# Degree counts in the bucket-rank loop, and node ranks by same-node sums on TensorE

## The diff under test

- The loop that counted edges per node is gone. The bucket loop makes the one-hot rows of `dst_b` (`hot_b`) as well, and 13 matmuls a group add the counts into a PSUM bank that is kept through the loop.
- The node ranks find the edges of one node in a column by TensorE: two matmuls per column add the products of the one-hots of the row (`turned_b`) and of the tile (`turned_a`), ScalarE takes Relu(x - 1), VectorE masks the earlier edges, and 13 matmuls with a column of ones sum them. The bucket ranks did it so already, with one matmul per column.
- The start of each key is looked up by two bf16 matmuls (high and low part) for each column in place of one f32 matmul.
- The broadcast rows are the destination's row on 128 partitions and its tile on 25, both bf16, in place of the row and the f32 node number on 128 partitions; the array of node numbers (`dst_key`) is no longer made.
- In both loops the sums of the column's earlier edges go to the bank of the look-ups, ahead of the signal `s_found`.

```diff
-            @each(dve, EI)
-            def _(i):
-                for k in range(2):
-                    if later(i):
-                        dve.wait_ge(s_cnt[k], i)
-                    one_hots(bass.ds((i * 2 + k) * EG, EG), k)
-
-            dve.wait_ge(s_deg, 1)
+            nc.vector.memset(S.type_col[SPARE:P], 0).then_inc(s_zero, 1)
+
             nc.vector.tensor_scalar(S.dinv[:], ps_deg[:, 0:NT], 1.0, None, ALU.add).then_inc(s_sum, 1)
...
             def prepare(g, k, n):
                 one_hots(bass.ds(g * EG, EG), k)
                 dve.wait_ge(s_row[k], (n + 1) * 32)
-                nc.vector.tensor_scalar(hot_t[k], low_row[:, k, :], S.iota_part[:, 0:1], None, ALU.is_equal).then_inc(s_turned, 1)
-                nc.vector.tensor_scalar(key[:, k], S.dst_node[:, bass.ds(g * EG, EG)], 1.0, None, ALU.mult).then_inc(s_key, 1)
-                dve.wait_ge(s_key, g + 1)
-                for c in range(EG):
-                    ins = nc.vector.scalar_tensor_tensor(out=same[:, c, :], in0=key_row[:, k, c * P:(c + 1) * P], scalar=key[:, k, c:c + 1],
-                                                         in1=after[:], op0=ALU.is_equal, op1=ALU.mult, accum_out=ahead[:, k, c:c + 1])
-                ins.then_inc(s_free[k], 1)
+                if later(n):
+                    dve.wait_ge(s_found, g - 1)
+                nc.vector.tensor_scalar(turned_a[:, k, :], high_row[:, k, :], S.iota_part[0:NT, 0:1], None, ALU.is_equal)
+                nc.vector.tensor_scalar(turned_b[:, k, :], low_row[:, k, :], S.iota_part[:, 0:1], None, ALU.is_equal).then_inc(s_turned, 1)
 
             prepare(0, 0, 0)
 
@@ -469,18 +459,25 @@
                     nc.vector.tensor_copy(begun[:, 0, :], begun[:, EG, :]).then_inc(s_carry, 1)
                     dve.wait_ge(s_carry, g + 1)
                     dve.wait_ge(s_prefix, g + 1)
-                    nc.vector.tensor_tensor(begun[:, 1:HC, :], ps_h[:, NT:HC * NT].rearrange("p (c h) -> p c h", h=NT),
+                    nc.vector.tensor_tensor(begun[:, 1:HC, :], ps_h[:, 0:EG * NT].rearrange("p (c h) -> p c h", h=NT),
                                             over(begun[:, 0, :], EG), ALU.add).then_inc(s_begun, 1)
-                    dve.wait_ge(s_free[k], i + 1)
+                    dve.wait_ge(s_begun, g + 1)
+                    nc.vector.tensor_copy(parts[:, 0], begun[:, 0:EG, :]).then_inc(s_parts, 1)
+                    dve.wait_ge(s_parts, g * 2 + 1)
+                    nc.vector.tensor_tensor(parts[:, 1], begun[:, 0:EG, :], parts[:, 0], ALU.subtract).then_inc(s_parts, 1)
                     if not (last_ and k):
                         prepare(g + 1, 1 - k, i + k)
+                    dve.wait_ge(s_pair, g + 1)
+                    if later(g):
+                        dve.wait_ge(s_found, g)
+                    nc.vector.tensor_tensor(pair_before, pair, over(before[:], EG), ALU.mult).then_inc(s_masked, 1)
                     dve.wait_ge(s_found, g + 1)
                     nc.vector.tensor_tensor(picked[:], ps_l[:, 0:EG * NT].rearrange("p (c h) -> p c h", h=NT), hot_a[:, k],
                                             ALU.mult).then_inc(s_picked, 1)
                     dve.wait_ge(s_picked, g + 1)
                     nc.vector.tensor_reduce(base[:], picked[:], AX_X, ALU.add).then_inc(s_base, 1)
                     dve.wait_ge(s_base, g + 1)
-                    nc.vector.tensor_tensor(place[:, bass.ds(g * EG, EG)], base[:], ahead[:, k], ALU.add).then_inc(s_rank, 1)
+                    nc.vector.tensor_tensor(place[:, bass.ds(g * EG, EG)], base[:], ps_a, ALU.add).then_inc(s_rank, 1)
...
-            @each(act, EI)
-            def _(i):
+            def load(g, k):
+                at = bass.ds(g * W, W)
+                act.dma_start(low_row[:, k, :], low_of[at].partition_broadcast(P)).then_inc(s_row[k], 16)
+                act.dma_start(high_row[:, k, :], high_of[at].partition_broadcast(NT)).then_inc(s_row[k], 16)
+
+            load(0, 0)
+            load(1, 1)
+
+            @both_ends(act, EI)
+            def _(i, first_, last_):
                 for k in range(2):
-                    if later(i):
-                        act.wait_ge(s_free[k], i)
-                    at = bass.ds((i * 2 + k) * W, W)
-                    act.dma_start(low_row[:, k, :], low_of[at].partition_broadcast(P)).then_inc(s_row[k], 16)
-                    act.dma_start(key_row[:, k, :], key_of[at].partition_broadcast(P)).then_inc(s_row[k], 16)
+                    g = i * 2 + k
+                    act.wait_ge(s_turned, g + 1)
+                    if not last_:
+                        load(g + 2, k)
+                    act.wait_ge(s_same, g + 1)
+                    if later(g):
+                        act.wait_ge(s_masked, g)
+                    nc.scalar.activation(pair.rearrange("p c e -> p (c e)"), ps_same.rearrange("p b e -> p (b e)")[:, 0:W], ACT.Relu,
+                                         bias=less[:, 0:1]).then_inc(s_pair, 1)
...
-            pe.wait_ge(s_zero, 1)
-
-            nc.tensor.matmul(ps_deg[:, 0:NT], zeros[:], zeros[:, 0:NT], start=True, stop=False, skip_group_check=True)
-
-            @each(pe, EI)
-            def _(i):
-                for k in range(2):
-                    pe.wait_ge(s_hots[k], i + 1)
-                    for c in range(EG):
-                        mm = nc.tensor.matmul(ps_deg[:, 0:NT], hot_b[:, k, c, :], hot_a[:, k, c, :],
-                                              start=False, stop=False, skip_group_check=True)
-                    mm.then_inc(s_cnt[k], 1)
-            nc.tensor.matmul(ps_deg[:, 0:NT], zeros[:], zeros[:, 0:NT], start=False, stop=True, skip_group_check=True).then_inc(s_deg, 1)
...
-            @each(pe, EI)
-            def _(i):
+            @both_ends(pe, EI)
+            def _(i, first_, last_):
                 for k in range(2):
                     g = i * 2 + k
-                    pe.wait_ge(s_hots[k], EI + i + 1)
+                    pe.wait_ge(s_turned, g + 1)
+
+                    if later(g):
+                        pe.wait_ge(s_pair, g)
+                    for b in range(4):
+                        for c in range(min(4, EG - b * 4)):
+                            at = slice((b * 4 + c) * P, (b * 4 + c + 1) * P)
+                            out = ps_same[:, b, c * P:(c + 1) * P]
+                            nc.tensor.matmul(out, turned_b[:, k, at], turned_b[:, k, at], start=True, stop=False)
+                            mm = nc.tensor.matmul(out, turned_a[:, k, at], turned_a[:, k, at], start=False, stop=True)
+                    mm.then_inc(s_same, 1)
+                    pe.wait_ge(s_hots, g + 1)
 
                     if later(g):
                         pe.wait_ge(s_begun, g)
                     for c in range(EG):
-                        n = EG - c
-                        mm = nc.tensor.matmul(ps_h[:, (c + 1) * NT:HC * NT], hot_b[:, k, c, :],
-                                              over(hot_a[:, k, c, :], n), start=(c == 0), stop=(c == EG - 1), skip_group_check=True)
+                        mm = nc.tensor.matmul(ps_h[:, c * NT:EG * NT], hot_b[:, k, c, :], over(hot_a[:, k, c, :], EG - c),
+                                              start=(c == 0), stop=(c == EG - 1), skip_group_check=True)
                     mm.then_inc(s_prefix, 1)
-                    pe.wait_ge(s_turned, g + 1)
-                    pe.wait_ge(s_begun, g + 1)
+                    pe.wait_ge(s_parts, g * 2 + 2)
 
                     if later(g):
-                        pe.wait_ge(s_picked, g)
+                        pe.wait_ge(s_rank, g)
                     for c in range(EG):
-                        mm = nc.tensor.matmul(ps_l[:, c * NT:(c + 1) * NT], hot_t[k][:, c * P:(c + 1) * P], begun[:, c, :],
-                                              start=True, stop=True)
+                        for z in range(2):
+                            mm = nc.tensor.matmul(ps_l[:, c * NT:(c + 1) * NT], turned_b[:, k, c * P:(c + 1) * P], parts[:, z, c, :],
+                                                  start=(z == 0), stop=(z == 1))
+                    pe.wait_ge(s_masked, g + 1)
+                    for c in range(EG):
+                        mm = nc.tensor.matmul(ps_a[:, c:c + 1], pair_before[:, c, :], one[:], start=True, stop=True)
                     mm.then_inc(s_found, 1)
 
...
+        ph.raw = S.raw[:].rearrange("p f c -> p (f c)").bitcast(BF16)
+        hot_b = ph.hot_b = ph.raw[:, 0:2 * W].rearrange("p (k c e) -> p k c e", k=2, e=P)
...
             def prepare(g, k, n):
                 cols = bass.ds(g * EG, EG)
+                nc.vector.tensor_tensor(hot_b[:, k], over(S.iota_row[:], EG), wide(S.dst_b[:, cols], P), ALU.is_equal)
                 nc.vector.tensor_tensor(hot_s[:, k], over(S.iota_row[:, 0:NT], EG), wide(S.src_a[:, cols], NT), ALU.is_equal)
...
-                        dve.wait_ge(s_ahead, g)
+                        dve.wait_ge(s_found, g)
```

(74 more changed lines are left out.)

## The computation

```python
edge_index = jnp.stack([src, dst])
...
rows, cols = edge_index[0], edge_index[1]
...
msgs = coefs[:, None] * inlayer[cols]
out = jax.ops.segment_sum(msgs, rows, num_segments=N)
...
deg = jax.ops.segment_sum(ones, col, num_segments=n)      # GCN: edges per node, and one for the loop
dinv = jnp.where(deg > 0, jax.lax.rsqrt(deg), jnp.zeros_like(deg))
```

## Where the time went without the edit

| | before |
|---|---|
| time, median of 3 runs | 10237.93 us (10235.07 to 10242.89) |
| profiled execution: time, span | 10235.12 us, 10233.2 us |
| bucket ranks (VectorE) | about 303 to 792 us |
| count of the edges of each node | 790 to 934 us |
| node ranks | 946 to 1519 us |
| scatters (GpSimd), first start to last end | 309.7 to 1586.4 us |
| start of the next phase | 1594 us |
| scatters started in 790 to 934 us; mean time from start to start | 66; 2.2 us |
| scatters started after 1518.6 us; time from start to start | 1.26 us each |
| TensorE clock granted, 250 to 1600 us | 0.50 (1.2 GHz) |

### Profiler output for the unedited kernel

The page is one execution under the profiler, slowest core; times in us unless marked ns, Lnnn a source line. Parts: engine busy times, 40 slices in busy tenths (PEclk is TensorE's granted clock), DMA queues, the critical chain, the costliest instruction groups (busy, mean ns, idle before and its releaser), DMA issues. The chain is left out here.

```text
span 10233.2 us, 150720 instructions
## 1 busy us (share of the span) xinstructions
PE 5615.6 (55%) x40227; PEld 4694.5 (46%) x40228; DVE 6079.7 (59%) x14393; ACT 2108.5 (21%) x4116; POOL 5198.0 (51%) x5010
## 2 busy tenths in 40 slices
PE   2564872333334444376433338667776496677754
PEld 1443771111113444366333328446665494466644
DVE  6669985777775554500344442467776524677756
ACT  0120003555551000000000000333332003333320
POOL 0688776777304777400377750057775000577750
PEclk6555555555555655588755559766666797666667
DMA  4001442222221222254321120754443207544431
GB/s 144 21 23 54 142 122 53 70 70 70 76 66 54 77 77 77 52 153 132 105 51 51 51 52 6 298 200 123 123 123 88 34 0 323 182 124 123 124 84 20
DMA packets 775787, 976.42 MB, mean 95 GB/s; under 512 B 230819, under 2 KB 589788, under 8 KB 749508
## 3 DMA queue, kind: packets, MB, share of 16 engines
q0 software_dynamic: 186880, 336.04, 13.2%
q1 hardware_dynamic: 290422, 415.17, 12.0%
q10 hardware_dynamic: 298318, 223.32, 7.5%
HBM read 639.97 MB, written 329.94 MB: 95 GB/s over the span
## 5 line engine op out<-in xcount | busy, mean ns | idle before, releaser
L1346 POOL DMA_INDIRECT att_ring<-kv_rows,rec_d x1664 | 1718.7, 1033 | 1969.3 <-issue 1153.4
L1792 PE MATMUL sum_o<-sum_ring,sum_hot 128*128 128x129 f32 (+1 forms) x3328 | 776.2, 427 | 1245.7 <-DVE sum_ring L1735 694.1
L824 POOL DMA_INDIRECT rec_s_dram<-scat_s_stage,scat_s_slots x806 | 1031.4, 1280 | 553.1 <-DMA scat_s_slots<-slot_s 311.7
L1792 PEld LDWEIGHTS sum_o<-sum_ring,sum_hot 128*128 128x128 f32 x3328 | 722.3, 329 | 1280.5 <-issue 1280.5
L1666 POOL DMA_INDIRECT sum_ring<-rows,rec_d x832 | 799.1, 960 | 988.1 <-ACTq L1654 722.2
L1666 POOL DMA_INDIRECT sum_ring<-in_x,rec_s x832 | 797.2, 958 | 765.9 <-POOLq L73 500.4
L1488 PE MATMUL att_o<-att_ring,att_hot 128*128 128x144 f32 x3328 | 808.3, 431 | 373.8 <-DVE acc L1389 373.8
L1488 PEld LDWEIGHTS att_o<-att_ring,att_hot 128*128 128x128 f32 x3328 | 751.4, 315 | 409.2 <-issue 225.6
L824 POOL DMA_INDIRECT rec_d_dram<-scat_d_stage,scat_d_slots x806 | 788.3, 978 | 259.5 <-issue 238.4
L1476 PE MATMUL att_q<-att_q_parts,att_hot_t 128*128 x4992 | 672.2, 264 | 232.8 <-issue 157.8
L1389 DVE TENSOR_TENSOR acc<-acc,att_o 128x144 f32 x1664 | 505.4, 304 | 345.4 <-issue 114.7
(11 more groups left out here) (498 smaller groups left out, 11612.0 us busy)
## 6 DMA issues: line engine op xcount, KB each, us to landing
kv_rows<-expkv_out SPq DMA_DIRECT2D x200, 1024.0 KB, 11.2
blocks<-acc ACTq DMA_DIRECT2D x135, 512.0 KB, 3.3
att_row<-row_d SPq DMA_DIRECT2D x208, 256.0 KB
acc<-dst_key ACTq DMA_DIRECT2D x62, 832.0 KB, 6.3
sum_block<-blocks SPq DMA_DIRECT2D x650, 64.0 KB
sum_block<-blocks ACTq DMA_DIRECT2D x600, 64.0 KB
sum_row<-row_s SPq DMA_DIRECT2D x104, 256.0 KB
att_ring<-kv_rows,rec_d POOLq DMA_INDIRECT x1664
```

The lines of the kernel that those rows point to most:

```text
L824: pool.indirect_dma_start(records, bass.IndirectOffsetOnAxis(ap=slots[:, k, c:c + 1].bitcast(U32), axis=0), stage[:, k, c, :], None).then_ ...
L1346: pool.indirect_dma_start(ring[:, g % U, c, 0:2 * D], None, table, bass.IndirectOffsetOnAxis(ap=records[:, at, field:field + 1].bitcast(U3 ...
L1792: mm = nc.tensor.matmul(sums(k, c), hot[:, k, c, :], ring[:, k, c, :], start=True, stop=True)
```

## Forecast, written ahead of the run

The ranks on VectorE and TensorE were to bound the scatter phase: 303 + 632 + 15 + 707 + 6 = 1663 us, next phase +70 us, less about 2 for one row array fewer; 10306 us expected, from 10258 to 10345.

## Timing with the edit

The kernel now needs 2.1% more time.

The changed kernel takes 10454.9 us (median of 4 runs, 10447.85 to 10462.54) against 10236.5 us: 1.0213 times the time before, interval 1.0195 to 1.023. That is +218 us. All of it lies in the scatter phase: the next phase starts at 1810.9 us, 217 us later than the 1594 us of before.

What follows compares the result with a forecast made beforehand.

Steps and rivals of the forecast that it cites:

- The direction, the place and the kind of end: Edge-scatter phase: the ranks, not GpSimd, set the end and the next phase starts near 1665 us; slower 0.85.
- the price of the doubled same-node matmuls: Node group: twice the same-key matmuls add 1.5 us, within a group of 11.4 us instead of 9.2.
- the forecast end of the ranks, 1663 us: Scatter phase: 303 start, 632 bucket groups, 15 counts and first look-ups, 707 node groups, 6 at the end.
- The move of the count: Bucket loop: 1.8 us node look-up and 0.5 us degree matmuls enter each group's path, 10.2 us instead of 7.9.
- 2.3 us in each of the 62 bucket groups: Bucket loop: estimate of GpSimd's blocked time per group beside VectorE's long operations.
- the estimate of 2.6 us: Node loop: GpSimd's blocked time per group, estimated beside 2.3 us for a bucket group.
- near 1625: Scatter phase: GpSimd, with more blocked time in both loops, ends near 1625 us, before the ranks at 1663.
- The way to the other side: Scatter phase: engines overlap better, GpSimd ends last, its 61 us degree-loop loss does not recur: 10175 us; faster 0.08.

## Looking back

### Why the prediction was wrong

The main cause of the measured +218 us: a group of the new node ranks takes 13.9 us (from 938 to 1803 us for 62) in place of 9.2 us, since VectorE now waits 6.2 us in each for TensorE, and 5.6 us of TensorE's time are 26 same-node matmuls that take turns between weights of 128 rows and of 25 rows. 62 x 4.7 = 290 us, less the 76 us from the end of the ranks of before to the start of the next phase (1518 and 1594 us, GpSimd being the last), gives about the delay of 217 us at the start of the next phase; the count's move into the bucket loop added 62 x 2.2 = 136 us to the ranks there and took away its own loop of 144. With the new node ranks alone, and the degrees counted as before, the kernel took 10466.8 us, as slow as the whole change. With the turns taken out in either of two ways it took 10366.1 and 10361.8 us: that gives back 89 to 93 of the 218 us, and what is left is GpSimd's later end (last scatter at 1707 and 1712 us, 1586 before).

1. **The direction, the place and the kind of end were right.** The forecast said that the ranks, not GpSimd, would set the end of the scatter phase and that the kernel would be slower. It said 10306 us, at most 10345; it was 10454.9.

2. **The step that failed is the price of the doubled same-node matmuls.** They were put at +1.5 us a group, on the ground that 13 such matmuls take 1.5 us in the bucket loop. The kernel needed +4.1 us: 26 take 5.6 us, not 3.0. 62 x 2.6 = 161 us, and the forecast end of the ranks, 1663 us, becomes 1824; measured 1810. The bucket loop's 13 have weights of one height (50 rows); the new 26 alternate. The row was read for its columns, and the change of rows between neighbours was not asked about. The trace of before had a sign of it: two of the 13 start 0.107 us apart, but from the last of them to the next matmul, of 128 rows, it is 0.24 us in every group. This term is not the whole miss: with it put right the kernel still took more than the 10345 us at which the forecast ended, because GpSimd then sets the end; its loss was priced too low as well (see 4).

3. **It is the alternation, not the adding and not the low weights.** With both weights 128 rows high, and the pairs still adding into the same columns, the 26 took 2.7 us and the kernel 10366.1 us. With the order changed to 13 of 128 rows and then 13 of 25, each 13 took 1.5 us and the kernel 10361.8 us in one run; there matmuls of one height start 0.107 us apart, and the one change of height between them takes 0.247 us. In the changed kernel each weight load starts 0.21 us after the start of the matmul ahead of it; with one height it starts together with that matmul. The page "TensorE: Matmul & The Clock Gate" of the Trainium skill (Step-by-step: what each phase is for) says that a weight load is pulled ahead of running matmuls when the row groups don't conflict or when it goes to the background weight buffer. The runs agree for neighbours of equal height (0.107 us from start to start) and show that 25 rows against 128 get no such overlap (0.217 us). Why the array does so is not shown.

4. **The move of the count was sized right for VectorE and wrong for GpSimd.** A bucket group was forecast at 10.2 us and took 10.1, and with the count moved alone VectorE finished its ranks at 1515 us, as before (1518). But GpSimd was forecast to lose 2.3 us in each of the 62 bucket groups, an estimate given without its working, and lost 3.7 (232 us in all; 100 before). With the new look-up in front, a scatter begun 0.1 to 0.3 us into it took 4.85 us on the mean (58 scatters) in place of 0.96, until five VectorE operations were over; before the change the longest took 2.5 to 2.8 us. Why it is held so long is not shown. That VectorE leaves no gap is not reason enough: beside the same five operations one scatter, begun 0.26 us into them, was out after 3.1 us, and in the counting loop of before, where VectorE idled for 0.9 us in all, a scatter took 1.9 us. The page "SBUF — State Buffer" of the Trainium skill (Who interferes with whom) says that a VectorE operation with two SBUF inputs contends with a GpSimd instruction that reads SBUF, and one in a two-port mode with GpSimd, and that the later one waits for the whole instruction. The scatters, which take their row numbers from SBUF, agree in being held up. The page also reports that a `tensor_tensor` did not stall a DMA; the 1.9 us in the counting loop, which is `tensor_tensor` alone, say otherwise, and here they decide. For the node groups the estimate of 2.6 us held (143 us over the 55 groups that fell into GpSimd's time).

5. **The second loss was hidden by the first.** In the changed kernel GpSimd finished at 1701 us, 109 us ahead of the ranks, so its longer stream cost nothing there. It shows when the turns are taken out, by padding the weights to 128 rows or by sorting them by height: both kernels stay near 10364 us, with GpSimd last, at 1707 and 1712 us, where the forecast had it near 1625. With the count moved alone GpSimd was last too (1659 us, against 1586 before), and the kernel took 10318.3 us, 1.0074 times the time before.

6. **The way to the other side did not open.** The strongest case for a faster kernel (10175 us) supposed that the 61 us that GpSimd lost beside the counting loop would not be lost again. They were lost twice over in the bucket loop: 232 us there, against 100 there and 62 in the counting loop before.

### What to carry to other kernels

Price a matmul by its neighbours too: two of 128 columns that take turns between weights of different height cost twice what a run of one height costs (0.217 us against 0.107), and padding the lower weights with zeros or sorting the run by height gives the time back. Work moved between loops keeps its length on the engine that does it, and not the harm that it does to another engine: the count's look-ups cost GpSimd 62 us in a loop of their own and 132 us in the bucket loop, where they stand in front of other operations that hold a scatter up. How long a scatter is held is to be measured in its new place, and not added up from the old one. And where two engines end close together, work out both ends; mending the later one only uncovers the other.

### What the runs showed of the hardware

- Start to start of 128-column bf16 matmuls at 1.2 GHz: 0.217 us with weights of 128 and 25 rows in turn; 0.107 us between neighbours of one height (25, 50 or 128 rows); 0.24 us at a single step from 50 rows to 128, from 128 to 25 or from 25 to 128.
- With 128 rows throughout, the mean granted clock from 930 to 1500 us was 0.65, a mean of stretches at 1.2 and at 2.4 GHz; it was 0.50 with the weights in turn, and 0.50 with the row products first. In the run that got more, the 13 prefix matmuls, right behind 26 matmuls 0.107 us apart, took 2.1 us in 13 of the 62 groups and 1.2 to 1.9 us in the others.
- An indirect DMA of GpSimd that takes 0.96 us alone took 4.94 us when it began 0.1 us into five VectorE operations without a gap, 3.11 us in a group where it began 0.26 us into the same five, and 1.9 us beside the `tensor_tensor` operations of the counting loop.
